# Mixture-of-experts kernel: expert 0's weights staged apart, tiles loaded once full, and unread transposes between the pairs of the first stage

**Trace summary.** The page is one execution under the profiler, slowest core; times in us unless marked ns, Lnnn a source line. Parts: engine busy times, 40 slices in busy tenths (PEclk is TensorE's granted clock), DMA queues, the critical chain, the costliest instruction groups (busy, mean ns, idle before and its releaser), DMA issues.

```text
span 579.2 us, 12128 instructions
## 1 busy us (share of the span) xinstructions
PE 503.4 (87%) x3418; PEld 469.5 (81%) x3419; DVE 345.3 (60%) x906; ACT 269.7 (47%) x575; POOL 306.9 (53%) x291
## 2 busy tenths in 40 slices
PE   1485855555999999999999999999999999999992
PEld 0474855445999999998999999999999999999992
DVE  4978688761665455647564756476537654665661
ACT  4787955141433444453455345534543454434530
POOL 3104677878923385469425833584459434924233
PEclk9999999985999999999999999999999999999997
DMA  4874543775452316423542254226412642232213
GB/s 127 260 255 129 167 168 112 220 208 169 148 130 40 49 30 183 77 37 121 100 72 37 91 127 73 36 84 135 69 26 74 160 53 40 49 49 29 27 18 38
DMA packets 41738, 58.19 MB, mean 100 GB/s; under 512 B 5504, under 2 KB 35328, under 8 KB 41568
## 3 DMA queue, kind: packets, MB, share of 16 engines
q0 software_dynamic: 18208, 35.27, 27.0%
q1 hardware_dynamic: 23168, 22.38, 13.6%
q10 hardware_dynamic: 320, 0.04, 0.0%
HBM read 32.40 MB, written 25.28 MB: 100 GB/s over the span
## 4 chain that ended last, share of the span: by engine, by line
PE 61%; POOL 7%; issue 7%; DVE 5%; ACT 4%; DMA 3%; ACTq 1%; POOLq 1%; DVEq 0%; SPq 0%
PE ps L1218 28%; PE ps L1255 20%; PE ps L1257 10%; POOL sent_rows L489 4%; PE ps L1200 2%; DMA out_dram<-y,dest 2%; POOL wts L528 2%; DVE hid_hi L1036 1%; ACT z L582 1%; PE ps L1133 1%; ACT wts L713 1%; ACT h_t L594 1%; DVE y_raw L1055 1%; DMA got<-sent_rows 1%; ACT hid L680 1%
## 5 line engine op out<-in xcount | busy, mean ns | idle before, releaser
L1218 PE MATMUL ps<-hin_hi,wts 128*128 128x256 f32 x1184 | 222.6, 286 | 3.4 <-DVE hin_lo L1015 3.4
L515 POOL DMA_INDIRECT out_dram<-y,dest x74 | 121.8, 1646 | 184.5 <-ACT y L702 129.5
L1255 PE MATMUL ps<-wts,hid_hi 128*128 x592 | 209.8, 395 | 0.9 <-DVE y_raw L1058 0.9
L1218 PEld LDWEIGHTS ps<-hin_hi,wts 128*128 128x128 f32 x1184 | 187.3, 192 | 4.2 <-issue 4.1
L1218 PE MATMUL ps<-hin_lo,wts 128*128 128x256 f32 x592 | 167.7, 283 | 0.0
L1257 PE MATMUL ps<-wts,hid_lo 128*128 x592 | 165.5, 280 | 0.0
L680 ACT ACTIVATE hid<-ps,b 128x256 f32<-128x256 f32 x296 | 113.2, 488 | 76.5 <-DVE dest L1030 68.4
L1255 PEld LDWEIGHTS ps<-wts,hid_hi 128*128 128x128 f32 x592 | 111.0, 188 | 26.7 <-issue 1.5
L1218 PEld LDWEIGHTS ps<-hin_lo,wts 128*128 128x128 f32 x592 | 113.7, 192 | 0.0
L1257 PEld LDWEIGHTS ps<-wts,hid_lo 128*128 128x128 f32 x592 | 111.2, 188 | 0.0
L702 ACT ACTIVATE y<-y_raw,gate 128x256 f32<-128x256 f32 x74 | 37.7, 510 | 151.9 <-DVE y_raw L1058 151.9
(11 more groups left out here) (172 smaller groups left out, 391.4 us busy)
## 6 DMA issues: line engine op xcount, KB each, us to landing
stage<-in_L_cond_exp_w_dram POOLq DMA_DIRECT2D x16, 1024.0 KB, 8.4
got<-sent_rows SPq DMA_DIRECT2D x37, 265.0 KB, 3.1
xin<-in_x_dram SPq DMA_DIRECT2D x8, 512.0 KB, 5.6
out_dram<-xr SPq DMA_DIRECT2D x8, 512.0 KB, 3.5
sent_rows<-pad_rows SPq DMA_DIRECT2D x9, 265.0 KB, 4.6
out_dram<-y,dest POOLq DMA_INDIRECT x74, 3.9
b_all<-in_L_cond_exp_b_dram SPq DMA_DIRECT2D x1, 1024.0 KB, 7.7
sent_rows<-rows,slot_u POOLq DMA_INDIRECT x64, 3.1
```

The costliest lines, as they stand in the source:

```text
L515: nc.gpsimd.indirect_dma_start(out=out, out_offset=bass.IndirectOffsetOnAxis(ap=dest[:, i, r:r + 1], axis=0), in_=y[:, i % 2, r, :], in_of ...
L1218: last = nc.tensor.matmul(hid_ps[:, k // 2, (k % 2) * ET:(k % 2 + 1) * ET], wts[:, off:off + P], part[:, i, tokens], start=(c == 0 and w = ...
L1255: nc.tensor.matmul(y_ps[r], hid_hi[:, i, tokens], w_sides[:, bass.ds(slot, 1), :, cols], start=(k == 0), stop=(k == FC - 1), skip_group_ch ...
```

**Old kernel.**

| what | value |
|---|---|
| time, median of 3 runs (us) | 582.56 (580.88 to 582.77) |
| profiled execution: time, span (us) | 580.8, 579.2 |
| TensorE busy | 503.4 us (87%) |
| VectorE, ScalarE, GpSimd busy | 345.3, 269.7, 306.9 us (60%, 47%, 53%) |
| chain that ended last: PE, POOL, DVE, ACT, DMA | 61%, 7%, 5%, 4%, 3% |

**Reference program.**

```python
# x: 16 samples x 256 tokens x 256 features; N = 4096 tokens in all, 8 experts, top 2
x = rotate_groups_of_four(x, theta, phi)                  # per sample
h = layernorm(x) * ln_g + ln_b
h_norm = (h - h.mean(1)) * rsqrt(h.var(1) + 1e-8)         # over the 256 tokens of a sample
gamma, beta = style_mlp(subj_emb[subject_ids])            # per sample
h = h_norm * (softplus(gamma) + 1e-8) + beta
probs = softmax(h @ router_w);  gates, idx = top_k(probs, 2);  gates /= gates.sum(-1)
hid  = relu(h @ exp_w1[e] + exp_b1[e])                    # 256 -> 1024, for the two chosen experts
eout = hid @ exp_w2[e] + exp_b2[e]                        # 1024 -> 256
return x + sum over the two experts of gate * eout
```

**Change tried.** Expert 0's weights are loaded into `hid` and a new buffer, `first_w2`, that shares its place with a later one, so that expert 1's can be loaded into `stage` while the first pairs are worked on; the low parts of expert 0 are computed by VectorE in two halves, one behind the routing of pair 6 and one behind the first step on tile 0, and ScalarE rounds expert 1's weights in the first stage. `EARLY` becomes (4, 4, 2, 1). `gate_exp` moves ahead of `fill_rows`, pair 7's logits ahead of pair 6's `rank`, and behind five of the pairs TensorE runs 20 transposes of the identity whose results nobody reads.

```diff
@@ -31,8 +31,9 @@
 MAXT = N * TOPK // ET + E - 1
 SURE = N * TOPK // ET
 
-EARLY = (4, 2, 1)
+EARLY = (4, 4, 2, 1)
 RB = 4
+FILLER = 20
 UNROLL = 4
 STAGES = 3
 PEEL = STAGES + UNROLL
@@ -189,6 +190,7 @@
             xin = sb_early("xin", [P, 2, PT, D])
             z = sb_early("z", [P, 2, PT, D])
             h_t = sb_early("h_t", [P, 2, DC, PT * P])
+            first_w2 = sb_early("first_w2", [P, FC * D])
         hid_hi = sb("hid_hi", [P, 2, FC * ET], F32R)
         hid_lo = sb("hid_lo", [P, 2, FC * ET], F32R)
 
@@ -248,6 +250,8 @@
         pads_in = sem("pads_in")
         pads_fixed = sem("pads_fixed")
         table_ready = sem("table_ready")
+        first_w_in = sem("first_w_in")
+        first_low = sem("first_low")
         stage_in = sem("stage_in")
         w_high = sem("w_high")
         w_ready = sem("w_ready")
@@ -460,7 +464,12 @@
                            allow_small_or_imprecise_dtypes=True).then_inc(consts, 1)
 
             pool.wait_ge(rotated, 2)
-            load_expert(0)
+            pool.dma_start(hid[:].rearrange("p (c f) -> p c f", c=DC),
+                           exp_w1[0].rearrange("(c p) f -> p c f", p=P)).then_inc(first_w_in, 16)
+            pool.dma_start(first_w2[:].rearrange("p (c d) -> p c d", c=FC),
+                           exp_w2[0].rearrange("(c p) d -> p c d", p=P)).then_inc(first_w_in, 16)
+            pool.wait_ge(rotated, 4)
+            load_expert(1)
             def split_static(e):
                 for q in range(PIECES):
                     cols = slice(q * PIECE, (q + 1) * PIECE)
@@ -480,9 +489,6 @@
             for g, pairs in enumerate(GROUPS):
                 pool.wait_ge(slots_ready, g + 1)
                 for n in pairs:
-                    if n == PAIRS - 3:
-                        pool.wait_ge(w_ready, 1)
-                        load_expert(1)
                     pool.wait_ge(rows_filled, n + 1)
                     for i in range(n % RB * PT, (n % RB + 1) * PT):
                         for k in range(TOPK):
@@ -614,11 +620,15 @@
                 act.wait_ge(log_ready, n + 1)
                 nc.scalar.activation(rs0[:], log_v[:], ACT.Exp, scale=-0.5).then_inc(rs0_ready, 1)
 
-            def high_half(e, h):
-
-                act.wait_ge(stage_in, 32 * (e + 1))
-                cols = slice(h * (WE // 2), (h + 1) * (WE // 2))
-                return nc.scalar.copy(wts[:, 2 * e * WE + cols.start:2 * e * WE + cols.stop], stage[:, cols])
+            def high_first(part, src):
+
+                act.wait_ge(first_w_in, 32)
+                return nc.scalar.copy(wts[:, part], src)
+
+            def high_second():
+
+                act.wait_ge(stage_in, 32)
+                nc.scalar.copy(wts[:, 2 * WE:3 * WE], stage[:]).then_inc(w_high, 1)
 
             products(0, 0)
             products(0, 1)
@@ -643,13 +653,15 @@
                 inverse_roots(n)
                 normalise(n)
                 apply_norm(n - 1)
-                fill_rows(n - 2)
                 if routed_at(n):
                     gate_exp(routed_at(n) - 1)
-                    if routed_at(n) == 1:
-                        high_half(0, 0)
-                    if routed_at(n) == 2:
-                        high_half(0, 1).then_inc(w_high, 1)
+                fill_rows(n - 2)
+                if routed_at(n) == 1:
+                    high_first(slice(0, DC * FF), hid[:])
+                if routed_at(n) == 2:
+                    high_first(slice(DC * FF, WE), first_w2[:]).then_inc(w_high, 1)
+                if routed_at(n) == 3:
+                    high_second()
             inverse_roots(PAIRS)
             fill_rows(PAIRS - 2)
             apply_norm(PAIRS - 1)
@@ -682,9 +694,6 @@
                                                             bias=b1[:, i, k:k + 1])
                                 if k % 2 == 1:
                                     last.then_inc(hid_read, 1)
-                            if isinstance(t, int) and t == 0:
-                                high_half(1, 0)
-                                high_half(1, 1).then_inc(w_high, 1)
 
                 if first_before_next(s):
                     evict()
@@ -709,7 +718,7 @@
                         with act.If(split > 0):
                             e = act.value_load(table[0:1, T_EXPERT, bass.ds(t, 1)], min_val=0, max_val=E - 1)
                             slot = act.value_load(table[0:1, T_SLOT, bass.ds(t, 1)], min_val=0, max_val=1)
-                            act.wait_ge(stage_in, (e + 3) * 32)
+                            act.wait_ge(stage_in, (e + 2) * 32)
                             nc.scalar.copy(wts[:, bass.ds(slot * (2 * WE), WE)], stage[:]).then_inc(w_high, 1)
 
             tile_loop(act, step)
@@ -935,14 +944,10 @@
                     nc.vector.tensor_scalar(tok[:], tok[:], float(GT * P), None, ALU.add)
                 nc.vector.tensor_copy(slot_u[:, :, rr], slot_f[:, :, tt]).then_inc(slots_ready, 1)
 
-            def low_halves(e):
-
-                for h in range(2):
-                    cols = slice(h * (WE // 2), (h + 1) * (WE // 2))
-                    hi = slice(2 * e * WE + cols.start, 2 * e * WE + cols.stop)
-                    lo = slice(hi.start + WE, hi.stop + WE)
-                    last = nc.vector.tensor_tensor(wts[:, lo], stage[:, cols], wts[:, hi], ALU.subtract)
-                last.then_inc(w_ready, 1)
+            def low_first(part, src):
+
+                lo = slice(part.start + WE, part.stop + WE)
+                return nc.vector.tensor_tensor(wts[:, lo], src, wts[:, part], ALU.subtract)
 
             style_start()
             dve.wait_ge(trig, 2)
@@ -994,10 +999,10 @@
             time_variances()
             newton(PAIRS)
             time_coefs(PAIRS - 1)
-            dve.wait_ge(w_high, 1)
-            low_halves(0)
             route(len(GROUPS) - 2)
             early_full(1)
+            dve.wait_ge(w_high, 1)
+            low_first(slice(0, DC * FF), hid[:]).then_inc(first_low, 1)
             route(len(GROUPS) - 1)
 
 
@@ -1060,6 +1065,7 @@
 
 
             step(0, 0, True)
+            low_first(slice(DC * FF, WE), first_w2[:]).then_inc(w_ready, 1)
 
             link(nc.vector.tensor_tensor(cnt[:], carry[0:1, :], ebase[0:1, :], ALU.subtract))
             link(nc.vector.tensor_tensor(over[:], cnt[:, :, None].to_broadcast([1, E, N // ET]),
@@ -1156,6 +1162,12 @@
                                                    ident[:])
                 last.then_inc(turned_back, 1)
 
+            def refill(n):
+
+                for i in range(FILLER):
+                    q = (i % (NB // P)) * P
+                    nc.tensor.transpose(zt_ps[n % 2][:, (i // (NB // P)) % 2, q:q + P], ident[:], ident[:])
+
             def rank(g):
 
                 tt = tiles_of(g)
@@ -1182,8 +1194,11 @@
                 if routed_at(n):
                     rank(routed_at(n) - 1)
                 logits_and_back(n - 1)
+                if n + 1 < PAIRS:
+                    pe.wait_ge(h_ready, n)
+                    refill(n + 1)
+            logits_and_back(PAIRS - 1)
             rank(len(GROUPS) - 2)
-            logits_and_back(PAIRS - 1)
             rank(len(GROUPS) - 1)
 
             def step(s, u, sure):
@@ -1204,8 +1219,8 @@
                 def first():
                     if exists(s, 1):
                         t, i = s - 1, (u - 1) % 2
-                        def first_layer(side, need):
-                            pe.wait_ge(w_ready, need)
+                        def first_layer(side, ready, need):
+                            pe.wait_ge(ready, need)
                             pe.wait_ge(hin_low, t + 1)
                             for k in range(FC):
                                 if later(s, 2) and k % 2 == 0:
@@ -1223,7 +1238,7 @@
                                     last.then_inc(l1_done, 1)
 
                         if isinstance(t, int) and t == 0:
-                            first_layer(0, 1)
+                            first_layer(0, first_low, 1)
                             pe.wait_ge(table_ready, 1)
                         else:
                             with if_real(pe, t, sure):
@@ -1231,9 +1246,9 @@
                                 need = pe.value_load(table[0:1, T_NEED, bass.ds(t, 1)], min_val=1, max_val=E)
 
                                 with pe.If(slot < 1):
-                                    first_layer(0, need)
+                                    first_layer(0, w_ready, need)
                                 with pe.Else():
-                                    first_layer(1, need)
+                                    first_layer(1, w_ready, need)
 
                 if first_before_next(s):
                     first()
```

**Outcome.** Run time went down by 1.2%.

The changed kernel takes 574.50 us (median of 4 runs, 573.83 to 575.88) against 582.65 us; the ratio is 0.9879, 95% interval 0.9861 to 0.9897, so about 8.2 us are gained. The profiled execution has a span of 572.3 us (579.2 before).

The account below looks back on a forecast made before the run. The prediction took TensorE's start on the tiles, held up by tile 2's read, as the bound. Up to 12 us for the earlier read and zero for the fillers gave 582.6 - 12 = about 570.5 us, range 564 to 582.

Parts of the forecast that it names:

- TensorE's start on the tiles sets the time: TensorE never idles from about 140 us, so its start counts; before that it waits 10.9 us for tile 2's DRAM read.
- tile 2 would be there about 12 us sooner: Tile 2's read follows pair 5, about 10 us sooner, and about 2 us of weight issue leaves GpSimd's chain: up to 12 us.
- the two ways in which a tile falls back to the late load: Tile 3 not full after pair 6: about 579 us; tile 1 after four pairs or tile 2 after six: about 592 us.
- tile 1's first layer would start near 126 us: On TensorE, tile 1's first layer starts near 126 us instead of 138.07, still after an idle stretch and at low clock.
- the 12 us of the sum: The whole gain, up to 12 us, from tile 2's earlier read and the weight issue out of GpSimd's way.
- the next bound: ScalarE's eviction of tile 0, ending at 124.7 us, with tile 1's rounding and low part behind it.
- little lies behind the eviction: After the eviction ends at 124.7 us only tile 1's rounding and low part follow, so the start is near 126 us.
- the unread transposes net zero: The 20 fillers on TensorE cost about 5 us and delay some pairs; quicker transposes may repay that, net zero.
- GpSimd's chain gets 2 us shorter: Expert 1's weight issue, about 2 us of GpSimd's chain at 105.65 us, is out of the way.

**Why the prediction had the right mechanism and too large a size.**

The forecast was a gain of 12 us, to 570.5; 8.2 us came (582.65 to 574.50). The cause of the gain is the loading rule: tiles 1, 2 and 3 are read one step sooner if already full. Put alone into the kernel before, that one line took the time from 582.77 to 572.60 us, 10.2 us, more than the whole change gained. With the old rule put back into the changed kernel 5.1 of the 8.2 us were lost. Beside the new rule the rest of the change costs about 1.9 us.

The starts are those of one profiled execution each, the times are medians:

| kernel | first layer of tile 1 starts (us) | time (us) |
|---|---|---|
| before | 138.07 | 582.65 |
| changed | 130.94 | 574.50 |
| before, with the loading rule alone | 129.64 | 572.60 |
| changed, with the old loading rule | 136.04 | 579.63 |
| changed, without the unread transposes | 129.28 | 572.63 |
| changed, rank product ahead of the logits again | 124.89 | 570.28 |

Two rows of VectorE's timeline in the kernel before are needed below. They show when the table of tiles and tile 1's low part were ready, at 120.2 and 129.47 us:

```profile
119.86 0.32 DVE L1093 TENSOR_SCALAR table<-table 1x39 int32<-1x39 int32 x1
...
128.78 0.69 DVE L1015 TENSOR_TENSOR hin_lo<-ps,hin_hi 128x512 fp32r<-128x512 f32 x1 [1.72 <-ACT hin_hi L668]
```

- **That TensorE's start on the tiles sets the time, and that a read holds it up: right.** The time follows the start of tile 1's first layer: it is 443.0 to 444.6 us more in the first five rows of the table, and 445.4 us more in the last, where a later step waits 0.91 us. With the old rule put back TensorE waits 9.7 us for the read again.
- **That tile 2 would be there about 12 us sooner: right.** Its read is asked for by 118.4 us instead of 132.10, and the transposes of tiles 1 and 2 run together at 123.61 us, where tile 2's began at 135.46 before. All four tiles were full when asked for, so neither of the two ways in which a tile falls back to the late load came about.
- **That tile 1's first layer would start near 126 us: this step failed.** It started at 130.94 us, so the 12 us of the sum became 7.1 at this start (6.9 between the spans of the two profiled executions, 8.2 between the medians). The prediction took ScalarE's eviction of tile 0, which ended at 124.7 us before, as the next bound and left it where it was. Of the 4.9 us that the start came too late, 3.1 lie in the later end of this eviction (127.84 us) and 1.8 behind it. The change moved the eviction: it starts at 124.82 us instead of 121.64, because VectorE's table of tiles, which it waits for, is ready 2.9 us later (123.1 against 120.2 us). In the changed kernel VectorE does one low part of the weights (2.28 us) between tile 0's rows and the table. The other part no longer stands ahead of pair 6's routing, which starts 4.2 us sooner (98.02 against 102.18 us). But VectorE then waits 4.47 us in that routing, because the rank product of the pair (the small matmuls from which each row gets its place) now stands behind pair 7's logits on TensorE. With only the rank product put back in its place the kernel took 570.28 us, 4.2 us less. That is nearly the predicted 570.5 by luck: the start was 124.89 us, not 126, the unread transposes ahead of pair 7 happened to take 1.2 us less in its profiled execution, and the read of tile 2 was waited for 3.9 us again.
- **That little lies behind the eviction: wrong too.** The forecast had 1.3 us from its end to the start; it was 3.1 (127.84 to 130.94 us). Tile 1's low part also waits for VectorE's split of tile 0's hidden rows, from 126.42 to 130.24 us. In the kernel before this was hidden: there tile 1's low part was ready by 129.47 us (the second row above), and nobody asked for it until tile 2 had landed. A step off the path was read as if it were free; with the loading rule alone, where ScalarE's rounding of expert 1's weights (3.58 us) still stands between the eviction and tile 1, the start was 129.64 us, not 126.
- **That the unread transposes net zero: wrong by 1.9 us.** Without them the kernel took 572.63 us, the same as with the loading rule alone (572.60). They did raise the clock (granted 0.50 from 80 to 86.8 us and 1.00 from 90.8 to 94.8 us), and the eight transposes of pair 7 took 1.04 us instead of 1.94. But the 20 in front took 4.17 us where the gap was 1.2 us wide, and pair 7 started 3.1 us later.
- **That GpSimd's chain gets 2 us shorter: true only for a while.** The last send of pair 5 starts at 114.31 us instead of 116.68, but the last of all ends at the same 139.5 us (139.4 before). From there on the sends that took longer than 0.97 us add 3.9 us, against 1.3 us in the kernel before; the last section shows that most of them end just behind an operation of VectorE.

**What to carry to other kernels.**

When a wait is taken away, the gain ends at whatever was hidden behind it: list what else the waiting step needs, and when each was ready in the profile before (here 129.47 us, 8.6 us ahead of the start at 138.07), and then ask which of these the same change moves. Compare filler work for the clock with the gap that it fills: here it took 4.17 us in a gap of 1.2, saved 0.9 us on the batch behind it, and cost the kernel 1.9 us. A small product behind a large batch makes its reader wait for the batch: VectorE waited 4.47 us for one, and moving that line back made the kernel 4.2 us faster.

**What the runs showed of the hardware.**

**A clock shown as full that was not.** The windows of the changed kernel (window, length, busy time of PE, PEld, DVE, ACT and POOL with counts, granted clock, DMA share, GB/s):

```profile
26.00:42.10 16.10, 14.13 (x64) 13.25 (x65) 11.87 (x60) 14.26 (x34) 1.60 (x2) 1.00 1.02 356
...
46.30:52.50 6.20, 6.16 (x63) 5.91 (x61) 5.07 (x22) 6.09 (x10) 2.31 (x3) 1.00 0.18 62
...
58.00:65.00 7.00, 6.93 (x32) 6.69 (x33) 4.38 (x26) 6.33 (x16) 5.33 (x6) 0.50 0.80 253
```

The first and the second read 1.00. Yet eight transposes of a pair take 1.97 us in the first (at 35.16 us), 1.04 us in the second (at 46.30 us) and 1.97 us again in the third (at 58.07 us), which reads 0.50, that is 1.2 GHz. So the 1.00 ahead of the first fall in this trace cannot be taken as 2.4 GHz; the durations say 1.2. The kernel before reads 1.00 over its whole first stage, with transposes of 1.97 us. Between the second and the third TensorE sat idle for 5.6 us.

**Sends that end behind VectorE.** GpSimd's timeline in the changed kernel has sends of 2.09 and 2.42 us among those of 0.97:

```profile
106.83 0.97 POOL L495 DMA_INDIRECT sent_rows<-rows,slot_u  x1 [0.30 <-issue]
108.10 2.09 POOL L495 DMA_INDIRECT sent_rows<-rows,slot_u  x1 [0.30 <-issue]
...
115.58 2.42 POOL L495 DMA_INDIRECT sent_rows<-rows,slot_u  x1 [0.30 <-issue]
```

VectorE's timeline, same kernel:

```profile
107.07 2.27 DVE L950 TENSOR_TENSOR wts<-hid,wts 128x2048 fp32r<-128x2048 f32 x1
...
114.88 2.28 DVE L950 TENSOR_TENSOR wts<-first_w,wts 128x2048 fp32r<-128x2048 f32 x1
```

Both long sends overlap one of VectorE's low parts of the weights and end 0.85 and 0.84 us after it (109.34 and 110.19; 117.16 and 118.00). Three more, of 1.56 to 1.68 us, end 0.83 or 0.84 us after a split of hidden rows into its low part. The kernel before has the same: two sends of 1.96 and 1.90 us beside its low parts, and two of 1.68 and 1.56 us beside the split. The Trainium skill, on the page "SBUF — State Buffer", section "SBUF: two separate sides", says that VectorE and GpSimd share one pair of SBUF ports as an exclusive lock: where a VectorE operation has two SBUF inputs and a GpSimd operation reads SBUF, the one that starts later blocks until the other's instruction ends. These sends agree with that where VectorE's operation was still running when the send began; the other direction, VectorE held up by a send, is not shown here.
